# Dense experts of a two-layer block: first products two slots ahead, one high half copied by VectorE

## Chip, cores and metric

The kernel runs on the 8 cores of one Trainium2 chip; each core runs the same program on its own inputs and none waits for another. The metric is the device time of the slowest core in microseconds, as the median over runs. TensorE, VectorE, ScalarE, GpSimd and SyncE are PE, DVE, ACT, POOL and SP in the rows.

## What is computed

The reference is a block of two layers over 8192 tokens of width 128; each layer is attention over a context and a feed-forward part, both added to x through a tanh gate. The change lies in the first layer's feed-forward part, a dense mixture of eight experts and one shared one:

```python
logits = xf @ gate_weight.T
scores = jax.nn.softmax(logits, axis=-1).T
k = S * CAPACITY
vals, idx = jax.lax.top_k(scores.reshape(-1), k)
gate = jnp.zeros((Ee, S), x.dtype).at[idx // S, idx % S].add(vals)
h = jax.nn.gelu(jnp.einsum('sd,edf->esf', xf, W1) + b1[:, None, :], approximate=True)
y = jnp.einsum('esf,efd->esd', h, W2) + b2[:, None, :]
out = jnp.einsum('es,esd->sd', gate, y)
shared = jax.nn.gelu(xf @ Ws1 + bs1, approximate=True) @ Ws2 + bs2
```

The top-k runs over the scores of all 8192 tokens and 8 experts; a core then applies the experts to its own 1024 tokens.

## The kernel before

The program is a row of blocks, and each block ends for all engines before the next begins: constants, first attention (to 268 us), first feed-forward part (to 413 us), then the second layer. The change touches `first_ffn` and the two tiles WH and WL that `program` makes for it.

**Slots.** A core has two groups of 512 tokens (GO = 2), and nine experts with the shared one first. A slot n is expert q = n // 2 on group b = n % 2; there are 18 slots. The hidden width 512 lies in four chunks c of 128 (FC = 4). All products are made of halves in f16: a value is a high half and a low half (what is left), and a product is three matmuls. For a slot the engines do this:
- TensorE, `w1(n)` (L716): for each chunk three matmuls into the PSUM bank c. A chunk waits until the bank was read for slot n-1. The first slot of an expert also waits for that expert's low weight halves (`w_lo`).
- ScalarE, `gelus(n)` (L848): for each chunk a gelu in f32 (HS, L856) and the same gelu in f16 (HH, L858), the high half. Then `output` (L860) takes an earlier slot's result out of PSUM (YS), and behind the first slot of an expert `high_weights` (L839) makes the high halves of the next expert's weights (WH).
- GpSimd, `low(n)` (L890): HL = HS - HH in two instructions of two chunks each, each waiting for its high halves; behind the first slot of an expert `low_weights` (L885) makes the next expert's low halves (WL).
- TensorE, `w2(n)` (L737): for each chunk twelve matmuls of 128 columns into the bank of the result. Chunks 0 and 1 wait for GpSimd's first half of the slot, chunks 2 and 3 for the second.
- VectorE, `add(n)` (L1029): four instructions that add gate times result to XT.

**The search.** Beside it the threshold of the top-k is found by 15 rounds of a search by four. In a round VectorE counts against three trial values (`count`, L948), TensorE sums the counts over the partitions (`total`, L763), and VectorE makes the next trials (`step`, L954). Then VectorE makes the gates in a chain of 14 steps (`choose_1`, `choose_2`), with products of TensorE (`choose`) between, and TensorE turns them (`turn_gates`). Where TensorE does its part is fixed by chunk numbers: slot n has eight, 8n to 8n+3 behind the chunks of its W1 and 8n+4 to 8n+7 behind those of its W2. Round r comes at chunk 3 + 16r // 3: even slots have one, behind chunk 3, odd slots two, behind chunks 0 and 5, up to slot 9. `choose` is at chunk 82 (slot 10), `turn_gates` at 97 (slot 12).

**The order** is written out by hand. TensorE: `w1(0)`, then for each n `w1(n + 1)` and `w2(n)`. ScalarE: `gelus(n)`, `output(n - 1)`, weights. GpSimd: `low(n)`, weights. VectorE goes through the slots too; of slot n it does the rounds that TensorE has there, and the adds that AHEAD gives it. `copy_high(n)`, with which VectorE would make high halves instead of ScalarE, has nothing to do, as `by_vector` is empty. HS, HH, HL, WH and WL have two buffers each.

```python
def need_high(eng, n, c):
    need(eng, act_hi, highs(n, c))
    need(eng, copied, copies(n, c))
...
for n in range(SLOTS):
    q, b = part(n)
    low(n)
    if b == 0 and 2 <= q + 1 <= E0:
        low_weights(q + 1)
```

Of the kernel before, what the change touches and what calls it, by code (L numbers as in the profile page):

```python
# [17 lines left out]
TG = 512  # L18
# [573 lines left out]
def first_ffn(nc, sem, P, W, X, XH, XL, SC, STATS, WR, WH, WL, V, ins):  # L592


    with ExitStack() as ctx:
        def sb(name, shape, dt):
            return ctx.enter_context(nc.sbuf_tensor(name, shape, dt))

        HS = sb("HS", [128, 2, FC, TG], F32)
        HH = sb("HH", [128, 2, FC, TG], F16)  # L600
        HL = sb("HL", [128, 2, FC, TG], F16)
        YS = sb("YS", [128, LATE - GO, TPG, D], F32)
# [44 lines left out]
        choose_at = total_at[-1] + 5  # L647
        turn_at = choose_at + 15
        CHOOSE, TURN = choose_at // CHUNKS, turn_at // CHUNKS
        GATE_STEPS = 14  # L650

        def by_vector(n):

            return ()

# [60 lines left out]
        def _(pe):  # L716
            def w1(n):
                q, b = part(n)
                w = q % 2
                if b == 0:  # L720
                    pe.wait_ge(w_lo, q + 1)
                if q == 0:
                    pe.wait_ge(n_lo, b + 1)
                for c in range(FC):
                    need(pe, gelu_done, FC * (n - 1) + c + 1)
                    if n == 0 and c == 2:
                        pe.wait_ge(xt_out, GO)
                    if n and c not in by_vector(n - 1):
                        pe.wait_ge(act_hi, highs(n - 1, c))
                    wc = slice(128 * c, 128 * c + 128)  # L730
                    for k, (a, x) in enumerate(((WH, XH), (WL, XH), (WH, XL))):
                        last = nc.tensor.matmul(P[:, c, :], a[:, w, wc], x[:, group(b)],  # L732
                                                start=(k == 0), stop=(k == 2))
                    last.then_inc(h_done, 1)
                    between(CHUNKS * (n - 1) + c)

            def w2(n):  # L737
                q, b = part(n)
                w, u = q % 2, n % 2
                released(pe, n - 2)  # L740
                for c in range(FC):
                    need_high(pe, n, c)
                    pe.wait_ge(low_done, 2 * n + 1 + c // 2)
                    wc = slice(F0 + 128 * c, F0 + 128 * c + 128)
                    for j in range(TPG):
                        cols = slice(128 * j, 128 * j + 128)
                        for k, (h, a) in enumerate(((HH, WH), (HH, WL), (HL, WH))):
                            last = nc.tensor.matmul(BY[u][:, cols], h[:, u, c, cols], a[:, w, wc],  # L748
                                                    start=(c == 0 and j == 0 and k == 0),
                                                    stop=(c == FC - 1 and k == 2), skip_group_check=True)  # L750
# [50 lines left out]
            for b in range(GO):  # L801
# [15 lines left out]
        def _(act):  # L817
# [21 lines left out]
            def high_weights(q):  # L839
                act.wait_ge(w_loaded[q % 3], 16 * (q // 3) + 16)  # L840
                need(act, y_done, GO * (q - 1))
                nc.scalar.activation(WH[:, q % 2], WR[:, q % 3, 0:WC0], ACT.Copy).then_inc(w_hi, 1)

            def gelus(n):
                q, _ = part(n)
                u = n % 2
                for c in range(FC):
# [4 lines left out]
                    if c == 0:  # L852
                        need(act, y_done, n - 1)
                        need(act, low_done, 2 * (n - 1))
                        need(act, copied, copies(n - 2, FC - 1) if n >= 2 else 0)
                    nc.scalar.activation(HS[:, u, c, :], P[:, c, :], ACT.Gelu_apprx_tanh, bias=bias).then_inc(gelu_done, 1)  # L856
# [19 lines left out]
        def _(pool):  # L876
# [8 lines left out]
            def low_weights(q):  # L885
                pool.wait_ge(w_hi, q + 1)
                nc.gpsimd.tensor_tensor(WL[:, q % 2], WR[:, q % 3, 0:WC0], WH[:, q % 2],
                                        ALU.subtract).then_inc(w_lo, 1)

            def low(n):  # L890
                need(pool, y_done, n - 1)
                for half in range(2):
                    hs = slice(2 * half, 2 * half + 2)
                    need_high(pool, n, hs.stop - 1)
                    nc.gpsimd.tensor_tensor(HL[:, n % 2, hs], HS[:, n % 2, hs], HH[:, n % 2, hs],  # L895
                                            ALU.subtract).then_inc(low_done, 1)
# [12 lines left out]
        def _(dve):  # L909
# [44 lines left out]
            def step(r):  # L954
# [8 lines left out]
                dve.wait_ge(stepped, at + 2)  # L963
                nc.vector.scalar_tensor_tensor(out=trial[:], in0=offers[:, 0 if last else r + 1], scalar=piece[:],
                                               in1=thr[:, r % 2:r % 2 + 1].to_broadcast([128, 3]),
                                               op0=ALU.bitwise_or, op1=ALU.bitwise_or).then_inc(stepped, 1)
                nc.vector.tensor_tensor(thr[:, (r + 1) % 2:(r + 1) % 2 + 1], thr[:, r % 2:r % 2 + 1], piece[:],
                                        ALU.bitwise_or).then_inc(stepped, 1)
                dve.wait_ge(stepped, at + 4 if last else at + 3)

            def copy_high(n):
                u = n % 2
                for c in by_vector(n):
                    dve.wait_ge(gelu_done, FC * n + c + 1)
                    need(dve, y_done, n - 1)
                    need(dve, low_done, 2 * (n - 1))
                    nc.vector.tensor_copy(HH[:, u, c, :], HS[:, u, c, :]).then_inc(copied, 1)

# [68 lines left out]
            for n in range(SLOTS):  # L1047
                rounds = [r for r in range(ROUNDS) if total_at[r] // CHUNKS == n]
                if n + 1 < SLOTS and not rounds:
                    copy_high(n + 1)  # L1050
                for r in rounds:
                    step(r)
                    if r + 1 < ROUNDS:
                        count(r + 1)
                    if r == rounds[0]:
                        copy_high(n + 1)
                    if r + 1 == ROUNDS:
                        choose_1()
# [715 lines left out]
def program(nc, ins, out):  # L1774
    with ExitStack() as ctx:
# [26 lines left out]
        with ExitStack() as first_layer:  # L1802
# [85 lines left out]
```

## Time and profile before

| | |
|---|---|
| time, median of 3 runs | 553.87 us (552.78 to 556.92) |
| profiled execution | 555.17 us |
| its span on the slowest core (core 4) | 553.4 us |
| other cores' spans | 538.7 to 551.7 us |
| TensorE, VectorE, ScalarE, GpSimd busy | 82%, 71%, 62%, 62% of the span |
| TensorE's mean granted clock, core 4 | 0.888 |

The span goes from the first to the last instruction of a core. Busy shares are means over all stages; a clock of 1.00 in a row is TensorE at 2.4 GHz and 0.50 is 1.2 GHz. Times within the span are counted from its start, on core 4 unless a row is said to be another core's.

### The profile page before, as it was taken

How to read it: one execution, taken by the hardware profiler on the slowest of the kernel's cores; microseconds unless marked ns; L12 is line 12 of the kernel's file. 1: busy time of each engine (PE TensorE's matmuls, PEld its weight loads, DVE VectorE, ACT ScalarE, POOL GpSimd, SP SyncE). 2: the span in 40 equal slices, each digit the busy share in tenths (PEclk: the TensorE clock that was granted, in tenths of full speed). 3: DMA queues.
4: the chain of work that ended last, by engine and by line, in shares of the span. 5: the costliest groups of instructions: out<-in, count | busy, mean ns of one | idle time of the engine just before them, and what ended most of it. 6: DMA issues, size and time to landing. Idle time of an engine off the chain costs nothing. (4 is left out here: it accounts for less than half of the span.)

```text
span 553.4 us, 15004 instructions; the slowest of 8 cores (538.7 to 553.4 us)
## 1 busy us (share of the span) xinstructions
PE 454.1 (82%) x5876; PEld 293.7 (53%) x5876; DVE 390.5 (71%) x854; ACT 343.7 (62%) x631; POOL 341.0 (62%) x314
## 2 busy tenths in 40 slices
PE   1558999999989889977688989975993778899986
PEld 1223555555555545544345757643671366578864
DVE  5736999888889768886479887886234149357776
ACT  3346788877878667753497989854752336254453
POOL 2115888888878667864177878779630027078871
PEclk9977999999999989998799999986886657688888
DMA  4266665555565664320002111100001000399940
GB/s 110 76 166 197 161 169 163 169 164 158 154 142 148 172 167 122 97 61 2 24 8 71 40 39 40 40 0 1 1 11 31 20 1 1 54 146 173 146 119 19
DMA packets 39526, 49.60 MB, mean 90 GB/s; under 512 B 6184, under 2 KB 28512, under 8 KB 39456
## 3 DMA queue, kind: packets, MB, share of 16 engines
q1 hardware_dynamic: 32544, 42.35, 30.4%
q10 hardware_dynamic: 6912, 6.29, 4.8%
q8 instruction: 47, 0.77, 0.6%
q14 instruction: 23, 0.19, 0.1%
HBM read 39.57 MB, written 9.05 MB: 88 GB/s over the span
## 5 line engine op out<-in xcount | busy, mean ns | idle before, releaser
L895 POOL TENSOR_TENSOR HL<-HS,HH 128x1024 f16<-128x1024 f32 x36 | 85.9, 2387 | 25.7 <-ACT HH L858 24.2
L531 DVE TENSOR_REDUCE mx<-P 128x16 bf16<-128x1024 f32 x64 | 77.4, 1209 | 24.4 <-PE P L268 22.3
L470 POOL TENSOR_TENSOR zh<-ES 128x512 f32<-128x512 f32 x64 | 82.1, 1283 | 10.2 <-ACT ES L405 10.1
L405 ACT ACTIVATE ES<-P 128x1024 f32<-128x1024 f32 x64 | 65.5, 1024 | 9.8 <-PE P L278 9.6
L1512 POOL TENSOR_TENSOR f_ac<-f_au,CB 128x512 f32<-128x512 f32 x32 | 46.6, 1478 | 24.6 <-DMA CB<-c_dram 21.9
L748 PE MATMUL P<-WH,HH 128*128 128x128 f16 x288 | 52.6, 226 | 6.9 <-POOL HL L895 6.2
L856 ACT ACTIVATE HS<-P,WR 128x512 f32<-128x512 f32 x72 | 51.3, 712 | 7.1 <-PE P L732 6.9
L479 POOL TENSOR_TENSOR VV<-v,rz 128x256 f32<-128x256 f32 x64 | 39.7, 621 | 23.7 <-DVE rz L543 21.0
L748 PE MATMUL P<-WH,HL 128*128 128x128 f16 x288 | 52.7, 227 | 0.0
L748 PE MATMUL P<-WL,HH 128*128 128x128 f16 x288 | 52.7, 226 | 0.0
L858 ACT ACTIVATE HH<-P,WR 128x512 f16<-128x512 f32 x72 | 51.7, 718 | 0.0
L268 PE MATMUL P<-QM,KS 96*64 96x256 f16 x512 | 42.5, 289 | 9.9 <-DMA QM<-qk_scratch 5.1
L458 POOL TENSOR_TENSOR x<-xg,x 128x512 f16<-128x512 f32 x16 | 18.6, 1162 | 50.2 <-ACT x L352 48.6
L415 ACT ACTIVATE OH<-P 128x128 f16<-128x128 f32 x64 | 17.5, 274 | 48.7 <-PE P L294 41.9
L278 PE MATMUL P<-mx,w_minus 128*128 128x512 bf16 x128 | 40.4, 399 | 6.6 <-DVE mx L531 6.2
L294 PE MATMUL P<-ES,VV 128*32 128x64 f32 x2048 | 43.2, 225 | 1.1 <-issue 1.0
L1613 DVE TENSOR_TENSOR f_hl<-f_ac,f_hh 128x512 fp32r<-128x512 f32 x32 | 31.6, 1001 | 16.5 <-ACT f_hh L1461 16.3
L537 DVE TENSOR_REDUCE zz<-zh 128x16 f32<-128x512 f32 x64 | 42.9, 670 | 0.0
L268 PEld LDWEIGHTS P<-QM,KS 96*64 96x64 f16 x512 | 24.3, 113 | 33.4 <-issue 22.0
L1453 ACT ACTIVATE f_silu<-P 128x512 f32<-128x512 f32 x34 | 20.3, 598 | 34.2 <-PE P L1388 30.7
L294 PEld LDWEIGHTS P<-ES,VV 128*32 128x32 f32 x2048 | 32.5, 111 | 8.8 <-issue 2.0
L748 PEld LDWEIGHTS P<-WH,HH 128*128 128x128 f16 x288 | 30.0, 104 | 9.7 <-issue 7.8
(332 smaller groups left out, 1374.1 us busy)
## 6 DMA issues: line engine op xcount, KB each, us to landing
qk_scratch<-qk SPq DMA_DIRECT2D x32, 256.0 KB, 4.0
CB<-c_dram SPq DMA_DIRECT2D x32, 256.0 KB, 12.1
QM<-qk_scratch SPq DMA_DIRECT2D x192, 32.0 KB
KS<-qk_scratch ACTq DMA_DIRECT2D x48, 128.0 KB
WR<-in_experts SPq DMA_DIRECT2D x9, 514.5 KB, 4.1
xg<-in_xT SPq DMA_DIRECT2D x16, 256.0 KB, 4.5
cg<-in_ctxT SPq DMA_DIRECT2D x16, 256.0 KB, 4.7
WR<-in_experts SPq DMA_DIRECT2D x8, 384.0 KB, 4.0
```

What stands on the lines that cost most here:

```text
L268: last = nc.tensor.matmul(S[n % 2][64 * hh:64 * hh + 64, u, 256 * half:256 * half + 256], KS[:, p, g, c0:c0 + 64], QM[:, p, g, :, c0:c0 + 64],
L278: last = nc.tensor.matmul(S[n % 2][:, u, :].rearrange("p (h l) -> p h l", l=L), W["minus"][:], mx[:, n % 2, HB * u:HB * u + HB].unsqueeze( ...
L294: last = nc.tensor.matmul(BO[b][32 * jq:32 * jq + 32, L * u:L * u + L], VV[:, b, u, jq, hg:hg + 2].rearrange("p g e d -> p (g e d)"), ES[: ...
L405: nc.scalar.activation(ES[:, n % ERING], s, ACT.Exp, scale=DH ** -0.5 / WSCALE ** 2).then_inc(exped, 1)
L470: nc.gpsimd.tensor_tensor(zh[:, n % ZRING], e[:, :, 0:L // 2], e[:, :, L // 2:L], ALU.add).then_inc(halved, 1)
L531: nc.vector.tensor_reduce(mx[:, n % 2], S[n % 2].rearrange("p u (h l) -> p (u h) l", l=L), AX.X, ALU.max).then_inc(maxed, 1)
L537: nc.vector.tensor_reduce(zz[:, b], zh[:, n % ZRING], AX.X, ALU.add).then_inc(summed, 1)
L748: last = nc.tensor.matmul(BY[u][:, cols], h[:, u, c, cols], a[:, w, wc], start=(c == 0 and j == 0 and k == 0), stop=(c == FC - 1 and k == ...
L856: nc.scalar.activation(HS[:, u, c, :], P[:, c, :], ACT.Gelu_apprx_tanh, bias=bias).then_inc(gelu_done, 1)
L858: nc.scalar.activation(HH[:, u, c, :], P[:, c, :], ACT.Gelu_apprx_tanh, bias=bias).then_inc(act_hi, 1)
L895: nc.gpsimd.tensor_tensor(HL[:, n % 2, hs], HS[:, n % 2, hs], HH[:, n % 2, hs], ALU.subtract).then_inc(low_done, 1)
L1512: nc.gpsimd.tensor_tensor(ac[:, n % RC, :], au[:, n % RA, :], CB[:, m % RB, k % CQ, :], ALU.mult).then_inc(weighted, 1)
```

## The change

1. `AHEAD0 = 2`: TensorE does `w1(0)` and `w1(1)` first, then for each n `w1(n + 2)` and `w2(n)`. The chunk numbers of W1 go with it: slot n's chunks 8n to 8n+3 are now behind W1 of slot n+2. HS, HH, HL, WH and WL have three buffers, and what waits for a buffer to be free waits for a slot one earlier. ScalarE's `output` is two slots behind.
2. `by_vector` gives VectorE the high half of chunk 3 in slots 0 to 14. `copy_high(n + 1)` stands behind the last round of slot n, or, where the slot has no round, at its beginning.
3. In `step` the two instructions with two tensors as operands become tensor_scalar, with the second value as a scalar of each partition.
4. `turn_gates` goes from chunk 97 to 103 (the end of slot 12), and the adds of slots 2 to 15 are spread over VectorE's slots 13 to 16 as 4, 4, 4, 2 instead of over 14 to 16 as 5, 5, 4.

```diff
+AHEAD0 = 2
...
-        HS = sb("HS", [128, 2, FC, TG], F32)
+        HS = sb("HS", [128, AHEAD0 + 1, FC, TG], F32)
...
-        turn_at = choose_at + 15
+        turn_at = choose_at + 21
...
         def by_vector(n):
-            return ()
+            return (FC - 1,) if n <= TURN + 2 else ()
...
-        AHEAD = {TURN + 2: range(GO, GO + 5), TURN + 3: range(GO + 5, LATE - 4), TURN + 4: range(LATE - 4, LATE)}
+        AHEAD = {TURN + 1: range(GO, GO + 4), TURN + 2: range(GO + 4, GO + 8), TURN + 3: range(GO + 8, LATE - 2),
+                 TURN + 4: range(LATE - 2, LATE)}
...
-                    between(CHUNKS * (n - 1) + c)
+                    between(CHUNKS * (n - AHEAD0) + c)
...
-            w1(0)
+            for n in range(AHEAD0):
+                w1(n)
             for n in range(SLOTS):
-                if n + 1 < SLOTS:
-                    w1(n + 1)
+                if n + AHEAD0 < SLOTS:
+                    w1(n + AHEAD0)
...
-                need(act, y_done, GO * (q - 1))
-                nc.scalar.activation(WH[:, q % 2], WR[:, q % 3, 0:WC0], ACT.Copy).then_inc(w_hi, 1)
+                need(act, y_done, GO * (q - 2))
+                nc.scalar.activation(WH[:, q % 3], WR[:, q % 3, 0:WC0], ACT.Copy).then_inc(w_hi, 1)
...
-                output(n - 1)
+                output(n - AHEAD0)
...
-                nc.vector.scalar_tensor_tensor(out=trial[:], in0=offers[:, 0 if last else r + 1], scalar=piece[:],
-                                               in1=thr[:, r % 2:r % 2 + 1].to_broadcast([128, 3]),
-                                               op0=ALU.bitwise_or, op1=ALU.bitwise_or).then_inc(stepped, 1)
-                nc.vector.tensor_tensor(thr[:, (r + 1) % 2:(r + 1) % 2 + 1], thr[:, r % 2:r % 2 + 1], piece[:],
+                nc.vector.tensor_scalar(trial[:], offers[:, 0 if last else r + 1], piece[:], thr[:, r % 2:r % 2 + 1],
+                                        ALU.bitwise_or, ALU.bitwise_or).then_inc(stepped, 1)
+                nc.vector.tensor_scalar(thr[:, (r + 1) % 2:(r + 1) % 2 + 1], thr[:, r % 2:r % 2 + 1], piece[:], None,
                                         ALU.bitwise_or).then_inc(stepped, 1)
...
-                if n + 1 < SLOTS and not rounds:
-                    copy_high(n + 1)
                 for r in rounds:
                     step(r)
                     if r + 1 < ROUNDS:
                         count(r + 1)
-                    if r == rounds[0]:
+                    if r == rounds[-1]:
                         copy_high(n + 1)
                     if r + 1 == ROUNDS:
                         choose_1()
                         choose_2()
+                if n + 1 < SLOTS and not rounds:
+                    copy_high(n + 1)
```

VectorE's queue before, from the second round of slot 1 to the first of slot 2: "reached", "piece" and "trial" are the steps of a round, cmp_ and cnt the counts, XT an add.

```order
L958 TENSOR_SCALAR reached,digit<-P 128x3 [waits totalled]
L961 TENSOR_SCALAR piece<-digit 128x1 [waits stepped]
L964 SCALAR_TENSOR_TENSOR trial<-offers,piece,thr 128x3 [waits stepped]
L967 TENSOR_TENSOR thr<-thr,piece 128x1
L951 TENSOR_SCALAR cmp_,cnt<-SC,trial 128x512 [waits totalled,stepped]
L951 TENSOR_SCALAR cmp_,cnt<-SC,trial 128x512 x2
L1042 SCALAR_TENSOR_TENSOR XT<-P,w_gf,XT 128x128 [waits xt_out,y_done]
```

The same place now:

```order
L963 TENSOR_SCALAR reached,digit<-P 128x3 [waits totalled]
L966 TENSOR_SCALAR piece<-digit 128x1 [waits stepped]
L969 TENSOR_SCALAR trial<-offers,piece,thr 128x3 [waits stepped]
L971 TENSOR_SCALAR thr<-thr,piece 128x1
L956 TENSOR_SCALAR cmp_,cnt<-SC,trial 128x512 [waits totalled,stepped]
L956 TENSOR_SCALAR cmp_,cnt<-SC,trial 128x512 x2
L981 CAST HH<-HS 128x512 [waits gelu_done]
L1046 SCALAR_TENSOR_TENSOR XT<-P,w_gf,XT 128x128 [waits xt_out,y_done]
```

The cast of slot 2's high half stands behind the three counts of this round.

GpSimd's queue before, the halves of slots 0 to 2, the weights of expert 2 and the first half of slot 3:

```order
L895 TENSOR_TENSOR HL<-HS,HH 128x1024 [waits act_hi] x4
L895 TENSOR_TENSOR HL<-HS,HH 128x1024 [waits act_hi,y_done]
L895 TENSOR_TENSOR HL<-HS,HH 128x1024 [waits act_hi]
L887 TENSOR_TENSOR WL<-WR,WH 128x1024 [waits w_hi]
L895 TENSOR_TENSOR HL<-HS,HH 128x1024 [waits act_hi,y_done]
```

And now:

```order
L900 TENSOR_TENSOR HL<-HS,HH 128x1024 [waits act_hi]
L900 TENSOR_TENSOR HL<-HS,HH 128x1024 [waits h_copied,act_hi] x5
L891 TENSOR_TENSOR WL<-WR,WH 128x1024 [waits w_hi]
L900 TENSOR_TENSOR HL<-HS,HH 128x1024 [waits h_copied,act_hi,y_done]
L900 TENSOR_TENSOR HL<-HS,HH 128x1024 [waits h_copied,act_hi]
```

The queue is the same; every half but the first now names VectorE's copies (h_copied) among what it waits for.

## Rows read from the trace of the kernel before

**Rows 1.** Busy time by stretches, core 4: PE, PEld, DVE, ACT, POOL; clock; DMA

```profile
300.00:320.00 20.00, 18.57 (x214) 13.61 (x211) 16.89 (x60) 17.43 (x30) 15.93 (x9) 1.00 0.18 54
```

**Rows 2.** Timeline of TensorE: start, duration (L732 W1, L748 W2, L765 total, L786 bias)

```profile
301.57 0.38 PE L732 MATMUL P<-XH,WH 128*128 128x512 f16 x1
...
306.35 0.22 PE L748 MATMUL P<-WH,HL 128*128 128x128 f16 x1
306.57 0.39 PE L765 MATMUL P<-cnt,w_ones 128*128 128x3 f32 x2
306.81 0.22 PE L748 MATMUL P<-WH,HH 128*128 128x128 f16 x1
...
354.57 0.38 PE L732 MATMUL P<-XH,WH 128*128 128x512 f16 x1
...
357.16 0.22 PE L748 MATMUL P<-WH,HH 128*128 128x128 f16 x1
...
359.84 0.38 PE L732 MATMUL P<-XH,WH 128*128 128x512 f16 x1
...
371.77 0.38 PE L732 MATMUL P<-XH,WH 128*128 128x512 f16 x1
...
388.38 2.39 PE L786 MATMUL P<-gt,b_rows 8*128 8x512 f32 x4
...
409.73 0.24 PE L748 MATMUL P<-WH,HL 128*128 128x128 f16 x1
```

**Rows 3.** The trial's line (ns min/median/max), then VectorE's timeline of one round

```profile
L964 DVE SCALAR_TENSOR_TENSOR trial<-offers,piece,thr x15: 222/1581/2117, 285.7 to 345.6; 128x3 int32<-128x3 int32 x15
...
306.99 0.16 DVE L958 TENSOR_SCALAR_CACHE_REDUCE reached<-P 128x3 f32<-128x3 f32 x1 [0.48 <-PE P L765]
...
307.38 0.22 DVE L964 SCALAR_TENSOR_TENSOR trial<-offers,piece,thr 128x3 int32<-128x3 int32 x1
...
309.65 0.08 DVE L951 DVE_READ_ACCUMULATOR cmp_<-SC,trial 128x1 f32 x1
```

**Rows 4.** Timeline of GpSimd

```profile
284.25 2.13 POOL L895 TENSOR_TENSOR HL<-HS,HH 128x1024 f16<-128x1024 f32 x1 [0.18 <-ACT HH L858]
...
309.97 2.13 POOL L887 TENSOR_TENSOR WL<-WR,WH 128x1024 f16<-128x1024 f32 x1 [0.21 <-ACT WH L842]
```

**Rows 5.** Timeline of ScalarE, the first two gelus

```profile
279.44 0.69 ACT L856 ACTIVATE HS<-P,WR 128x512 f32<-128x512 f32 x1
280.02 0.68 ACT L858 ACTIVATE HH<-P,WR 128x512 f16<-128x512 f32 x1
```

**Rows 6.** Timeline of VectorE and GpSimd: two casts of the copy's form

```profile
276.40 0.43 DVE L922 CAST XH<-HS 128x512 f16<-128x512 f32 x1
...
276.91 1.16 POOL L900 TENSOR_TENSOR XL<-HS,XH 128x512 f16<-128x512 f32 x1 [5.89 <-DVE XH L922]
...
277.46 0.89 DVE L922 CAST XH<-HS 128x512 f16<-128x512 f32 x1
```

**Rows 7.** Core 0 by stretches of 1 us behind its first stall (columns of rows 1)

```profile
365.00:366.00 1.00, 1.00 (x6) 0.57 (x4) 0.26 (x1) 0.00 (x0) 1.00 (x1) 0.50 0.00 0
...
368.00:369.00 1.00, 1.00 (x16) 1.00 (x15) 1.00 (x5) 0.99 (x3) 0.00 (x0) 0.82 0.00 0
```

**Rows 8.** Timeline of VectorE in the choice: the scan and a step

```profile
350.64 1.22 DVE L1006 TENSOR_TENSOR_SCAN cmp_<-w_one_row,P 128x512 f32<-128x512 f32 x1 [0.79 <-PE P L770]
351.90 0.69 DVE L1007 TENSOR_REDUCE whole<-P 128x8 f32<-128x512 f32 x1
```

**Rows 9.** Timelines of TensorE and VectorE, and GpSimd's line: the stalls

```profile
365.37 1.87 PE L779 MATMUL P<-w_ident,gates 128*8 128x128 f32 x8 [4.07 <-DVE gates L1019]
...
368.55 11.62 DVE L1042 SCALAR_TENSOR_TENSOR XT<-YS,gates,XT 128x128 f32<-128x128 f32 x44
...
382.30 0.27 PE L748 MATMUL P<-WH,HH 128*128 128x128 f16 x1 [6.22 <-POOL HL L895]
...
L895 POOL TENSOR_TENSOR HL<-HS,HH x36: 2115/2129/11098, 281.9 to 406.0; 128x1024 f16<-128x1024 f32 x36
```

More of the change, by code:

```diff
@@ L597, in sb @@
             return ctx.enter_context(nc.sbuf_tensor(name, shape, dt))
-        HS = sb("HS", [128, 2, FC, TG], F32)
-        HH = sb("HH", [128, 2, FC, TG], F16)
-        HL = sb("HL", [128, 2, FC, TG], F16)
+        HS = sb("HS", [128, AHEAD0 + 1, FC, TG], F32)
+        HH = sb("HH", [128, AHEAD0 + 1, FC, TG], F16)
+        HL = sb("HL", [128, AHEAD0 + 1, FC, TG], F16)
         YS = sb("YS", [128, LATE - GO, TPG, D], F32)
@@ L718, in w1 @@
                 q, b = part(n)
-                w = q % 2
+                w = q % 3
                 if b == 0:
@@ L734, in w1 @@
                     last.then_inc(h_done, 1)
-                    between(CHUNKS * (n - 1) + c)
+                    between(CHUNKS * (n - AHEAD0) + c)
             def w2(n):
                 q, b = part(n)
-                w, u = q % 2, n % 2
+                w, u, v = q % 3, n % 2, n % (AHEAD0 + 1)
                 released(pe, n - 2)
@@ L747, in w2 @@
                         for k, (h, a) in enumerate(((HH, WH), (HH, WL), (HL, WH))):
-                            last = nc.tensor.matmul(BY[u][:, cols], h[:, u, c, cols], a[:, w, wc],
+                            last = nc.tensor.matmul(BY[u][:, cols], h[:, v, c, cols], a[:, w, wc],
                                                     start=(c == 0 and j == 0 and k == 0),
@@ L852, in gelus @@
                     if c == 0:
-                        need(act, y_done, n - 1)
-                        need(act, low_done, 2 * (n - 1))
-                        need(act, copied, copies(n - 2, FC - 1) if n >= 2 else 0)
+                        last = n - AHEAD0 - 1
+                        need(act, y_done, last + 1)
+                        need(act, low_done, 2 * (last + 1))
+                        need(act, copied, copies(last, FC - 1) if last >= 0 else 0)
                     nc.scalar.activation(HS[:, u, c, :], P[:, c, :], ACT.Gelu_apprx_tanh, bias=bias).then_inc(gelu_done, 1)
@@ L886, in low_weights @@
                 pool.wait_ge(w_hi, q + 1)
-                nc.gpsimd.tensor_tensor(WL[:, q % 2], WR[:, q % 3, 0:WC0], WH[:, q % 2],
+                nc.gpsimd.tensor_tensor(WL[:, q % 3], WR[:, q % 3, 0:WC0], WH[:, q % 3],
                                         ALU.subtract).then_inc(w_lo, 1)
             def low(n):
-                need(pool, y_done, n - 1)
+                u = n % (AHEAD0 + 1)
+                need(pool, y_done, n - AHEAD0)
                 for half in range(2):
@@ L894, in low @@
                     need_high(pool, n, hs.stop - 1)
-                    nc.gpsimd.tensor_tensor(HL[:, n % 2, hs], HS[:, n % 2, hs], HH[:, n % 2, hs],
+                    nc.gpsimd.tensor_tensor(HL[:, u, hs], HS[:, u, hs], HH[:, u, hs],
                                             ALU.subtract).then_inc(low_done, 1)
@@ L971, in copy_high @@
             def copy_high(n):
-                u = n % 2
+                u = n % (AHEAD0 + 1)
                 for c in by_vector(n):
                     dve.wait_ge(gelu_done, FC * n + c + 1)
-                    need(dve, y_done, n - 1)
-                    need(dve, low_done, 2 * (n - 1))
+                    need(dve, y_done, n - AHEAD0)
+                    need(dve, low_done, 2 * (n - AHEAD0))
                     nc.vector.tensor_copy(HH[:, u, c, :], HS[:, u, c, :]).then_inc(copied, 1)
@@ L1808, in program @@
             WR = of_first("WR", [128, 3, RC0], F32)
-            WH = of_first("WH", [128, 2, WC0], F16)
-            WL = of_first("WL", [128, 2, WC0], F16)
+            WH = of_first("WH", [128, 3, WC0], F16)
+            WL = of_first("WL", [128, 3, WC0], F16)
             with ExitStack() as early:
```

2 lines of the change are left out of this document (1 added, 1 removed).

## The prediction

> **What bounds the kernel now.** I read the page first: five busy engines, and a chain that ended last which begins only in the second layer, because every stage ends for all engines together. So the stage of the change, the first experts, is read by itself: what it loses or gains goes into the time one to one. Then the busy time by stretches: between 300 and 320 us TensorE, VectorE, ScalarE and GpSimd are each busy for 15.9 to 18.6 of 20 us [rows 1], so none is the bound by share, and the order of the waits must decide. Then TensorE in order of time: the W1 of slot 4 starts at 301.57 and that of slot 12 at 354.57, so two slots take 53.0 / 4 = 13.25 us; a whole W1 takes 357.16 - 354.57 = 2.59 us, a whole W2 359.84 - 357.16 = 2.68, and a total of the search pushed in between 306.41 (306.35 and one step of 0.06) and 306.81, which is 0.40 [rows 2]. Two slots with three totals are then 2 x 5.27 + 1.2 = 11.7 us of TensorE's work: 1.5 us of 13.25 are waits.
>
> Those waits come from the search. VectorE's round: total at 306.57, "reached" at 306.99, trial at 307.38, last count read at 309.73 [rows 3]. That is 0.42 + 2.74 us when the trial takes 0.22; but its median is 1.58 and its longest 2.12; what makes it wait is, by the casts of [rows 6], an instruction of GpSimd that runs at the time. Three such rounds in two slots, at 3.2 to 5 us each, are 10 to 15 us: the search sets the pace now. GpSimd needs four halves and one weight split of 2.13 each in two slots, 10.7 us and the small gaps between them [rows 4].
>
> **The search step.** The trial gets one tensor operand. If it then no longer waits for GpSimd, up to 1.36 us of each of 15 rounds (1.58 - 0.22) goes. That is the gain that the change could have: the 1.5 us of waits in two slots. Bounds of the new trial are 0.22 and 2.12 us [rows 3]. I take 0.2, since in the order below GpSimd mostly stands idle when a trial comes. The other new step has one element a row; I cost it like the old.
>
> **The copy and where it stands.** ScalarE loses 15 second gelus of 0.57 us (280.02 - 279.44, [rows 5]), 8.6 us, but is not what anyone waits for then; no gain. VectorE gets 15 casts. The two casts of this form took 0.43 us beside an idle GpSimd, and 0.89 where one was running until 278.07 [rows 6]: 0.43 plus up to 2.2 of wait. I take 0.43, as GpSimd will be waiting for the cast.
>
> For the place is what counts. VectorE copies the high half of slot n+1 after the last search round of slot n, behind its three counts. Slots 1, 3, 5, 7, 9 have their last round after W2's second chunk. GpSimd's second half of slot n+1 waits for that copy; behind it in GpSimd's queue stands the low half of the next expert's weights; and TensorE wants that at its very next W1, because W1 is now two slots ahead and no longer one. Between the total and this W1 TensorE has half a W2 to do. Before, nothing on this path came from VectorE.
>
> The loop of two slots, from the start of W1 of an even slot (times from [rows 2 to 4, 6]): TensorE goes W1 2.59, total 0.40, W2 2.68, first chunk of W1, total, the rest of W1 (2.59 + 0.40 together), half of W2 1.34: 10.0 us, then the third total. From this total: 0.42 to "reached", 2.74 to the last count, 0.43 cast, 0.18 until GpSimd starts (the idle before the half at 284.25), 2.13 half, 2.13 weights: 8.1 us with a step between. Together 18.1. TensorE has 1.7 us of work in the last 8.1 and idles 6.4. ScalarE, the other halves and the rounds before are done in time: count of the second round 9.5 against 10.0, first half of the next slot 10.8 against 13.2.
>
> A stall of that length costs clock. In core 0 the clock granted has fallen from 2.4 to 1.2 GHz (0.50) when TensorE works again in the slice of 365 us, behind the stall of 4 us for the gates, and is back only within that of 368 (0.82) [rows 7]: some 4.2 us from the first work on, of which half is lost, 2.1 us. All of it lies in the loop's 10.0. So 20.2 us, where 13.25 are now. Bounds: 0, should the clock hold, and 2.1.
>
> Sum. (1) Start: TensorE now does W1 of slot 2 ahead of the first W2, and this waits for 14 gelus, 279.44 + 13 x 0.57 + 0.6 = 287.5; then 0.65 + 0.40 + 2.68 + 2.99 + 1.34 = 8.1 to the total of slot 1, and 8.1 on: W1 of slot 4 at 303.7, against 301.57: +2.1. (2) Slots 4 to 12: three loops of 20.2, and one without counts (the last round has none, -2.0) of 18.2: 78.8 against 53.0: +25.8. (3) The choice: W1 of slot 12 to W1 of slot 14, now 371.77 - 354.57 = 17.2. VectorE copies for slot 11 only behind the whole choice. At half clock the product that the scan needs is done at 5.5; the scan 1.26, nine steps at 0.73 and the gates are 8.3 beside an idle GpSimd [rows 8], to 13.8; three casts to 14.9; half of slot 11 to 17.0, slot 12's two to 21.4, weights 23.6: +6.4. The stall of 4.07 us for the gates that is there now [rows 9] goes, since they are made long before they are turned; these waits come in its place. (4) The end: W1 of slot 14 to the last W2, now 409.79 - 371.77 = 38.0. After: W1 at half clock 4.7, W2 2.7, gates turned 0.9, copied 1.3, cast 0.3: 9.9. Then the adds follow in one run, as their inputs have long been there, whatever slot they are put in: 48 x 0.264 (11.62 / 44) = 12.7. Now such a run of 44 starves one half of GpSimd for 11.1 us, and TensorE idles 6.22 [rows 9]; it will be slot 14's second half, and the weights of the last expert stand behind it: 22.6 + 2.1 + 2.1 = 26.9. W1 4.7, bias about 2 (2.39 now, [rows 2]), W2 2.7, W1 2.6, three W2 8.0: 47.0: +9.0.
>
> 2.1 + 25.8 + 6.4 + 9.0 = 43.3 us on the profiled execution of 555.2 us (span 553.4): 598.5. The median of the runs is 553.9, so 597.
>
> Rings of three cost nothing: same instructions, and the buffers they free (weights, gelu outputs) are waited for less.
>
> **Rivals.** (a) Not slower: the copies land early and GpSimd sets the pace, with 5 x 2.13 + 2 x 0.43 + 0.5 of gaps = 12.0 for two slots: 1.2 x 4 = 5 less, and the 4.07 stall with its clock (6) gone too: 543 us. For it: busy shares allow it. Against: it decides from the count of the even slot's copy being done by 10.8 in the loop, and it ends at 13.2 since the total stands behind half of a W2 in TensorE's order. (b) Late copies, but the clock holds through these stalls (six times 2.1: -12.6), or GpSimd gets in between the adds (-10): 584 to 587. Against: core 0's shorter stall lost the clock, and the one run of adds let nothing in. (c) The trial still waits for GpSimd: casts show that one tensor operand is no protection [rows 6]. In the loop only the second round meets a running half, and its count then comes about 0.9 late: 4 x 0.9, 601 us. For 128x3 no row shows it. The Trainium skill, SBUF — State Buffer, section Who interferes with whom, says that tensor_scalar too can take the pair of ports that VectorE and GpSimd share, and the one who comes second waits for the whole instruction; the casts of [rows 6] agree, and by that rule (c) holds. (d) Waits cancel with gains: no change, 554.
>
> **Chances.** Forecast 0.66; (c) 0.15; (b) 0.12; (a) 0.04; (d) 0.03. A change of under 1% is about what a measurement here can't tell from none: faster 0.04, same 0.03, slower 0.93. The range takes in (b)'s and (c)'s times, with some 6 us for what I mis-size in (3) and (4) on top: 583 to 607.
>
> **What would show it.** TensorE idle some 6 us before the first W1 matmul of slots 4, 6, 8, 10 and 12, released by the weight split of GpSimd; GpSimd idle before the second half of even slots, released by the cast; granted clock 0.50 after each; trial at about 0.2 us; 20 us between the W1 of even slots; a run of some 48 adds. I am wrong if W1 of slots 6 to 10 starts without a wait, or if two slots take under 14 us.

## The result, and the profile after

| | before | after |
|---|---|---|
| time, median of 4 runs each | 554.0 us (552.78 to 556.92) | 596.49 us (594.39 to 599.38) |
| ratio, 95% interval | | 1.076 (1.072 to 1.080) |
| profiled execution, slowest core | 555.17 us, span 553.4 | 596.98 us, span 595.3 |
| VectorE, ScalarE, GpSimd busy in all | 390.5, 343.7, 341.0 us | 395.4, 335.3, 341.6 us |

The change makes the kernel 7.6% slower. The engines' work is nearly the same; what is added is waiting. From its first W1 to its last product, the stage took 130.9 to 134.9 us on the eight cores and now takes 172.0 to 174.1. In some executions of any kernel here the four cores of one die show a lower clock throughout and take longer; ratios leave these out, and where all runs of a kernel were so, only its median is given.

The page's groups of the changed kernel show where two engines wait now (busy, mean ns | idle before, what ended it). GpSimd's idle time before its halves was 25.7 us and ended by ScalarE; now VectorE's copy ends it. TensorE's wait before W1 is new.

```profile
L900 POOL TENSOR_TENSOR HL<-HS,HH 128x1024 f16<-128x1024 f32 x36 | 87.2, 2437 | 66.2 <-DVE HH L981 61.6
L734 PE MATMUL P<-XH,WH 128*128 128x512 f16 x72 | 31.9, 443 | 38.8 <-POOL WL L891 34.6
```

TensorE's timeline after (core 0; W1 is L734, a total L767, W2 L750): W1 of slots 4 and 6 with the third of the totals between, W1 of slots 12 and 14, and the last stall.

```profile
312.55 0.61 PE L734 MATMUL P<-XH,WH 128*128 128x512 f16 x1 [6.09 <-POOL WL L891]
...
324.98 0.39 PE L767 MATMUL P<-cnt,w_ones 128*128 128x3 f32 x2 [0.90 <-DVE cmp_ L956]
...
332.94 0.61 PE L734 MATMUL P<-XH,WH 128*128 128x512 f16 x1 [6.21 <-POOL WL L891]
...
392.45 0.61 PE L734 MATMUL P<-XH,WH 128*128 128x512 f16 x1 [4.44 <-POOL WL L891]
...
416.05 0.61 PE L734 MATMUL P<-XH,WH 128*128 128x512 f16 x1 [4.84 <-POOL WL L891]
...
453.31 0.26 PE L750 MATMUL P<-WH,HH 128*128 128x128 f16 x1 [8.21 <-POOL HL L900]
```

Two slots take 332.94 - 312.55 = 20.39 us, where [rows 2] gave 13.25. Follow the stall back from 332.94 through VectorE's timeline and then GpSimd's:

```profile
321.83 0.97 DVE L969 TENSOR_SCALAR trial<-offers,piece,thr 128x3 int32<-128x3 int32 x1
...
325.40 0.16 DVE L963 TENSOR_SCALAR_CACHE_REDUCE reached<-P 128x3 f32<-128x3 f32 x1 [0.48 <-PE P L767]
...
325.79 0.29 DVE L969 TENSOR_SCALAR trial<-offers,piece,thr 128x3 int32<-128x3 int32 x1
...
328.12 0.08 DVE L956 DVE_READ_ACCUMULATOR cmp_<-SC,trial 128x1 f32 x1
328.12 0.42 DVE L981 CAST HH<-HS 128x512 f16<-128x512 f32 x1
```

```profile
320.64 4.23 POOL L900 TENSOR_TENSOR HL<-HS,HH 128x1024 f16<-128x1024 f32 x2 [6.07 <-DVE HH L981]
328.69 2.12 POOL L900 TENSOR_TENSOR HL<-HS,HH 128x1024 f16<-128x1024 f32 x1 [3.82 <-DVE HH L981]
330.76 2.12 POOL L891 TENSOR_TENSOR WL<-WR,WH 128x1024 f16<-128x1024 f32 x1
```

From the third total at 324.98 the chain runs without a gap: round, cast, half, weight split, W1. GpSimd stood idle 3.82 us before the half with nothing to do but wait for the cast. The stall also costs clock, as [rows 7] had it; core 0 by stretches of 1 us:

```profile
332.00:333.00 1.00, 0.06 (x1) 0.07 (x2) 0.00 (x0) 0.00 (x0) 1.00 (x2) 0.50 0.00 0
...
336.00:337.00 1.00, 1.00 (x4) 0.35 (x3) 0.00 (x0) 0.99 (x3) 0.00 (x0) 0.56 0.00 0
337.00:338.00 1.00, 1.00 (x13) 0.82 (x12) 0.18 (x3) 1.00 (x2) 0.00 (x0) 1.00 0.00 0
```

TensorE works again at 332.94, and at 0.50, which is 1.2 GHz, until about 336.9: 3.9 us, of which half is lost.

### The profile page after: what moved, and what is told of

Same layout as the page of the kernel before. It is cut to its first block and busy times, and to the rows that moved or that the text cites. A ratio compares the mean times of both kernels' runs of the same rounds, so it can differ in the third digit from the quotient of the medians.

```text
span 595.3 us, 15050 instructions; the slowest of 8 cores (583.4 to 595.3 us)
## 1 busy us (share of the span) xinstructions
PE 453.7 (76%) x5876; PEld 283.8 (48%) x5876; DVE 395.4 (66%) x869; ACT 335.3 (56%) x616; POOL 341.6 (57%) x314
## 5 line engine op out<-in xcount | busy, mean ns | idle before, releaser
L900 POOL TENSOR_TENSOR HL<-HS,HH 128x1024 f16<-128x1024 f32 x36 | 87.2, 2437 | 66.2 <-DVE HH L981 61.6
L532 DVE TENSOR_REDUCE mx<-P 128x16 bf16<-128x1024 f32 x64 | 77.3, 1209 | 28.9 <-PE P L269 26.9
L471 POOL TENSOR_TENSOR zh<-ES 128x512 f32<-128x512 f32 x64 | 82.1, 1282 | 11.3 <-ACT ES L406 11.2
L734 PE MATMUL P<-XH,WH 128*128 128x512 f16 x72 | 31.9, 443 | 38.8 <-POOL WL L891 34.6
L750 PE MATMUL P<-WH,HH 128*128 128x128 f16 x288 | 50.7, 222 | 11.3 <-POOL HL L900 11.3
L269 PE MATMUL P<-QM,KS 96*64 96x256 f16 x512 | 43.3, 294 | 13.2 <-DMA QM<-qk_scratch 6.9
L750 PE MATMUL P<-WL,HH 128*128 128x128 f16 x288 | 50.7, 222 | 0.0
L750 PE MATMUL P<-WH,HL 128*128 128x128 f16 x288 | 50.7, 222 | 0.0
L1617 DVE TENSOR_TENSOR f_hl<-f_ac,f_hh 128x512 fp32r<-128x512 f32 x32 | 35.5, 1120 | 11.5 <-ACT f_hh L1465 11.5
L862 ACT ACTIVATE HH<-P,WR 128x512 f16<-128x512 f32 x57 | 40.7, 714 | 0.0
L1457 ACT ACTIVATE f_silu<-P 128x512 f32<-128x512 f32 x34 | 20.4, 599 | 30.1 <-PE P L1392 28.1
## 6 DMA issues: line engine op xcount, KB each, us to landing
CB<-c_dram SPq DMA_DIRECT2D x32, 256.0 KB, 11.3
```

The lines of the kernel that those rows point to most:

```text
L269: last = nc.tensor.matmul(S[n % 2][64 * hh:64 * hh + 64, u, 256 * half:256 * half + 256], KS[:, p, g, c0:c0 + 64], QM[:, p, g, :, c0:c0 + 64],
L471: nc.gpsimd.tensor_tensor(zh[:, n % ZRING], e[:, :, 0:L // 2], e[:, :, L // 2:L], ALU.add).then_inc(halved, 1)
L532: nc.vector.tensor_reduce(mx[:, n % 2], S[n % 2].rearrange("p u (h l) -> p (u h) l", l=L), AX.X, ALU.max).then_inc(maxed, 1)
L750: last = nc.tensor.matmul(BY[u][:, cols], h[:, v, c, cols], a[:, w, wc], start=(c == 0 and j == 0 and k == 0), stop=(c == FC - 1 and k == ...
L900: nc.gpsimd.tensor_tensor(HL[:, u, hs], HS[:, u, hs], HH[:, u, hs], ALU.subtract).then_inc(low_done, 1)
L1617: nc.vector.tensor_tensor(hl[:, n % RH, :], product(n), hh[:, n % RH, :].bitcast(F32), ALU.subtract).then_inc(lo, 1)
```

## Experiments

Each starts from the changed kernel (its line numbers) or, where said, from the one before. Times are medians of all runs; ratios are to the kernel before, run beside each experiment (552.83 to 554.59 us). The change itself was not run again beside them, so where a difference to its 596.49 us is small, the stage in the profiled executions decides.

**1. Without the copies.**

```diff
-            return (FC - 1,) if n <= TURN + 2 else ()
+            return ()
```

> Left out of the change: VectorE's copies (ScalarE makes all high halves again); W1 two slots ahead, rings of three and the new search step stay. Theory A (GpSimd's second half waits for a copy that stands behind three counts, the weight split waits behind that half, and W1 two slots ahead wants the weights at once): the stall of 6.2 us before W1 of slots 4 to 12 is gone, two slots take 12.0 to 13.3 us, the time is 540 to 557. Theory B (two slots ahead is itself the harm, since half a W2 stands between a total and the W1 that follows): two slots still take 18 us or more, the time is 580 or more. Theory C (VectorE's share for the copies): as A here, but not in the next kernel.

556.99 us, ratio 1.007 (1.005 to 1.010). Theory B falls: with W1 two slots ahead and no copy the stalls are gone, and W1 of slot 4 to W1 of slot 12 takes 359.74 - 304.62 = 55.1 us against 79.9. So the copies are some 38 to 40 of the 42.5 us (596.49 - 556.99 is 39.5; against the kernel before, 42.5 falls to 4.2). But two slots take 13.7 us, above the 12.0 to 13.3 expected, and this kernel is no faster than the one before. Core 7: W1 of slots 8 and 10; the trial, by its line (ns min/median/max) and once in VectorE's timeline; the weights that GpSimd splits beside that trial and, later, beside the adds; and W1 of slot 16.

```profile
332.25 0.38 PE L734 MATMUL P<-XH,WH 128*128 128x512 f16 x1
...
345.91 0.38 PE L734 MATMUL P<-XH,WH 128*128 128x512 f16 x1
...
396.45 0.61 PE L734 MATMUL P<-XH,WH 128*128 128x512 f16 x1 [10.62 <-POOL WL L891]
```

```profile
L969 DVE TENSOR_SCALAR trial<-offers,piece,thr x15: 733/1621/1825, 295.5 to 359.0; 128x3 int32<-128x3 int32 x15
...
340.82 1.33 DVE L969 TENSOR_SCALAR trial<-offers,piece,thr 128x3 int32<-128x3 int32 x1
```

```profile
340.13 2.00 POOL L891 TENSOR_TENSOR WL<-WR,WH 128x1024 f16<-128x1024 f32 x1
...
381.39 15.01 POOL L891 TENSOR_TENSOR WL<-WR,WH 128x1024 f16<-128x1024 f32 x1
```

The new trial waits as the old one did: it ends at 342.15, and GpSimd's instruction at 342.13. The Trainium skill (SBUF — State Buffer, Who interferes with whom) says that whoever comes second to the shared ports waits for the whole instruction, and names tensor_scalar among the operations that can take them; the trace agrees, with 1.33 us here and 1.62 at the median. In the changed kernel the median is 0.29 only because GpSimd mostly stands idle there. At the end a run of 48 adds starves the last weights for 15.0 us.

**2. The copy ahead of the rounds.**

```diff
+                if n + 1 < SLOTS:
+                    copy_high(n + 1)
                 for r in rounds:
...
-                    if r == rounds[-1]:
-                        copy_high(n + 1)
...
-                if n + 1 < SLOTS and not rounds:
-                    copy_high(n + 1)
```

> The copy of slot n+1 stands at the beginning of VectorE's slot n, ahead of its rounds, not behind the last one; all else as in the change. Theory A (the place of the copy): second halves no longer wait for it, two slots take 12 to 14 us, the time is within 8 us of the kernel without copies (540 to 560). Theory B (two slots ahead is the harm): 580 or more. Theory C (the copies themselves, by VectorE's time or the waits they cause, are the harm): 575 or more, with the kernel without copies at 557 or less.

565.31 us, ratio 1.022 (1.019 to 1.026). The place is most of the harm: 31 us come back. It missed the upper end of 560 by 5 us, and is 8 us over the kernel without copies. Of these only 1.5 lie in the loops: W1 of slot 4 to slot 12 takes 56.6 us, and the cast now stands ahead of a round, whose trial waits up to 2.0 us. The other 7.8 lie between W1 of slot 12 and W1 of slot 14, 20.8 us against 13.0: the copy of slot 11 still stands behind the whole choice of the gates, and GpSimd waits 11.73 us for it. So it is the place again (both lines of core 6):

```profile
L969 DVE TENSOR_SCALAR trial<-offers,piece,thr x15: 288/1746/2000, 294.1 to 360.5; 128x3 int32<-128x3 int32 x15
...
373.38 6.51 POOL L900 TENSOR_TENSOR HL<-HS,HH 128x1024 f16<-128x1024 f32 x3 [11.73 <-DVE HH L981]
```

**3. The new step alone, in the kernel before.**

```diff
-                nc.vector.scalar_tensor_tensor(out=trial[:], ...
+                nc.vector.tensor_scalar(trial[:], ...
```

> The kernel before with the search step of one tensor operand alone. The trial took 1.58 us at the median before and 0.29 after. If that wait was the 1.5 us by which two slots were above TensorE's 11.7: two slots go from 13.25 to about 12.0, the time to 546 to 549. If another wait comes last in its place (ScalarE's or GpSimd's), 552 to 556, with the trial's median at 0.3 all the same. If the trial still waits for GpSimd in one round of each loop, its longest is 1 to 2 us.

554.69 us, ratio 1.002 (0.998 to 1.006): nothing. The trial's line there reads 287/1576/2119 ns, where [rows 3] had 222/1581/2117. The time is that of the second case, but not by its reason: no other wait took over, the trial itself waits as before. What was read as its new size, 0.29 us, was GpSimd standing idle in the changed kernel.

**4. Late copies, but W1 one slot ahead.**

```diff
-AHEAD0 = 2
+AHEAD0 = 1
```

> The changed kernel with W1 one slot ahead (AHEAD0 = 1, rings of two) and the copies behind the last round. Theory A: the copy is as late as in the change, but W1 of the odd slot and the first half of the even slot's W2, 5.7 us of work, lie between the total and the second half that waits for the copy, and the weights are wanted a slot later: stalls of 0 to 2 us a loop, two slots 13 to 15.5 us, the time 550 to 568. Theory C (a late copy is dear wherever W1 stands): two slots 18 us or more, 580 or more.

562.18 us, ratio 1.019 (1.014 to 1.023). Theory A: the same late copy costs 9 us here (562.18 beside 552.83) and 42.5 two slots ahead; the four loops take 59.9 to 61.6 us on the eight cores, where the kernel before takes 53.0 and the change 79.9. It is the meeting of the two that is dear. On core 1 the weights are hardly waited for, and the total for 2.55 us:

```profile
324.07 0.39 PE L734 MATMUL P<-XH,WH 128*128 128x512 f16 x1 [0.50 <-POOL WL L891]
...
330.86 0.39 PE L767 MATMUL P<-cnt,w_ones 128*128 128x3 f32 x2 [2.55 <-DVE cmp_ L956]
...
338.86 0.39 PE L734 MATMUL P<-XH,WH 128*128 128x512 f16 x1 [0.51 <-POOL WL L891]
```

**5. The weights ahead of the half that waits.**

```diff
                                             ALU.subtract).then_inc(low_done, 1)
+                    q, b = part(n)
+                    if half == 0 and b == 0 and 2 <= q + 1 <= E0:
+                        low_weights(q + 1)
```

> GpSimd's order alone is changed: the weight split of the next expert stands between the two halves of an even slot, ahead of the half that waits for VectorE's late copy. Theory A (the chain copy, half, weights, W1): W1 of slots 4 to 12 starts without a wait; the second half of W2 comes 0 to 1 us late; then the search is what is left, with rounds of about 4.5 us, since GpSimd works beside the trials again: two slots 13.5 to 15.5 us, the time 555 to 570. Rival (the copy's lateness costs the same through W2, as HH and HL of the slot are late anyway): two slots above 17 us, 580 or more.

559.87 us, ratio 1.008 (1.003 to 1.013). One instruction of GpSimd moved past one other, with every copy as late as before, takes 36.6 us off. This pins the chain: what cost was that the weights stood behind the waiting half. On core 0 the W1 of slots 10 and 12 wait 0.15 and 0.29 us, 13.71 apart:

```profile
346.16 0.39 PE L734 MATMUL P<-XH,WH 128*128 128x512 f16 x1 [0.15 <-POOL WL L891]
...
359.87 0.39 PE L734 MATMUL P<-XH,WH 128*128 128x512 f16 x1 [0.29 <-POOL WL L891]
```

**6. The old step in the changed kernel** (experiment 3 the other way).

> The changed kernel with the old search step (two tensor operands). If one tensor operand is no protection against GpSimd, the old form waits in the same round of each loop and nowhere else: the trial about 0.22 us where GpSimd stands and 1 to 2 us where it runs, the time that of the change, 594 to 600. If the new form does protect: 605 or more, with two slots at 22 us.

594.67 us, ratio 1.072 (1.062 to 1.083), as the change. The trial's line shows 0.22 where GpSimd stands and 1.51 where it runs, for the old form too; only the second round of each loop waits:

```profile
L969 DVE SCALAR_TENSOR_TENSOR trial<-offers,piece,thr x15: 222/223/1514, 300.3 to 388.7; 128x3 int32<-128x3 int32 x15
```

**7. TensorE kept at work through four stalls.**

```diff
+                if b == 0 and 2 <= q <= 5:
+                    for k in range(24):
+                        nc.tensor.matmul(P[:, 7, :], WH[:, (q - 1) % 3, 0:128], XH[:, group(0)], start=True, stop=True)
                 if b == 0:
                     pe.wait_ge(w_lo, q + 1)
```

> Added to the change: 24 matmuls of 512 columns without a reader, ahead of TensorE's wait for the weights at slots 4, 6, 8 and 10, so that TensorE is at work through 5.1 us of each stall of 6.2. If the stalls cost 2.0 us each of clock on top of their length (W1 at 0.50 behind them): the granted clock stays at 1.00 in W1 of these slots, W1 takes 2.6 us and not 4.7, two slots 18.4 us and not 20.4, four times: 588 (586 to 591). If the clock falls for another reason or W1's speed is not on the path: 595 to 599.

587.45 us, ratio 1.059 (1.052 to 1.067): 9.0 us less than the change, with work added; 7.8 of it lie between W1 of slot 4 and of slot 12 (72.1 us, where the change took 79.9). Core 7 (L724 are the added matmuls): 351.48 - 332.97 = 18.5 us for two slots, W1 at 0.39 a matmul and not 0.61.

```profile
332.97 0.39 PE L737 MATMUL P<-XH,WH 128*128 128x512 f16 x1 [1.05 <-POOL WL L894]
...
345.09 5.34 PE L724 MATMUL P<-XH,WH 128*128 128x512 f16 x24
351.48 0.39 PE L737 MATMUL P<-XH,WH 128*128 128x512 f16 x1 [1.05 <-POOL WL L894]
```

So the clock's share of a loop is 20.4 - 18.5 = 1.9 us, where 2.1 were predicted.

**8. The adds held.**

```diff
                 for m in AHEAD.get(n, ()):
+                    need(dve, low_done, min(2 * n + 4, 2 * SLOTS))
                     add(m)
```

> Added to the change: in slots 13 to 16 VectorE starts its adds only when GpSimd has done both halves of the next slot, so that the 56 adds come as three runs of 16 and one of 8 and not as one. If one run starves GpSimd's last half (W2 idle 8.2 us, clock 2 us behind it): the stall shrinks to 4 us or less, the time 586 to 592. If the adds end last whatever their place (they then stand behind the last W2): 595 to 602.

590.8 us, ratio 1.066 (1.059 to 1.073), 5.7 less than the change. But the hold did not split the run as intended. GpSimd got its halves done between the first adds, so that the condition was met when VectorE came to it: 48 adds still came as one, and only the last 8 waited. The first half of slot 17 took 11.20 us beside them and the stall shrank from 8.21 to 6.64 us, not to 4 or less; in the change these were 56 adds and 12.78 us. Eight adds less (8 x 0.264 = 2.1 us) shorten the half by 1.6, which fits the theory, but runs of 16 were not tested. Nor is the gain 5.7 us: the stage takes 171.0 to 173.6 us against 172.0 to 174.1, about 1 us less, and the rest lies outside the stage, where this edit changes nothing. Core 7, VectorE, GpSimd and TensorE:

```profile
425.07 21.90 DVE L1046 SCALAR_TENSOR_TENSOR XT<-YS,gates,XT 128x128 f32<-128x128 f32 x48 [2.31 <-POOL HL L900]
...
437.75 11.20 POOL L900 TENSOR_TENSOR HL<-HS,HH 128x1024 f16<-128x1024 f32 x1 [2.22 <-issue]
...
449.10 0.27 PE L750 MATMUL P<-WH,HH 128*128 128x128 f16 x1 [6.64 <-POOL HL L900]
```

**9. Three trials of one value a row, in the kernel before.**

```diff
-                nc.vector.scalar_tensor_tensor(out=trial[:], ...
+                for k in range(3):
+                    nc.vector.tensor_scalar(trial[:, k:k + 1], offers[:, 0 if last else r + 1, k:k + 1], piece[:],
+                                            thr[:, r % 2:r % 2 + 1], ALU.bitwise_or, ALU.bitwise_or).then_inc(stepped, 1)
```

> The kernel before with the three trial values made by three instructions of one value a row, not by one of three. The step on thr, one value a row, took 0.20 us at the least, the median and the most, beside GpSimd too, where the trial's median was 1.6 us. If size is what makes the trial wait: each of the three takes 0.2 us, a round about 3.6 us and not 4.6, the search no longer sets the pace, two slots go from 13.25 to 12.0 to 12.5 us (GpSimd's 12.0 is next), the time to 546 to 550. If an instruction of one value a row waits too when it comes first: 552 to 558, and the first of the three takes over 1 us.

552.81 us, ratio 0.996 (0.990 to 1.002). The trial no longer waits (its line, 45 instructions, none over 0.28 us), and yet the time is the same: a miss. Below the line: W1 of slots 8 and 10 on core 2, then on core 5; and the stretch 296 to 346 us on both (TensorE's busy time first, the granted clock third from the end).

```profile
L965 DVE TENSOR_SCALAR trial<-offers,piece,thr x45: 263/266/274, 291.3 to 352.2; 128x1 int32<-128x1 int32 x45
```

```profile
321.04 0.38 PE L732 MATMUL P<-XH,WH 128*128 128x512 f16 x1
...
332.37 0.38 PE L732 MATMUL P<-XH,WH 128*128 128x512 f16 x1
...
333.19 0.44 PE L732 MATMUL P<-XH,WH 128*128 128x512 f16 x1
...
346.33 0.44 PE L732 MATMUL P<-XH,WH 128*128 128x512 f16 x1
```

```profile
296.00:346.00 50.00, 49.77 (x555) 36.58 (x553) 41.12 (x160) 48.01 (x82) 45.92 (x23) 1.00 0.16 45
...
296.00:346.00 50.00, 50.00 (x490) 37.26 (x489) 37.39 (x157) 43.38 (x73) 40.66 (x20) 0.81 0.13 43
```

The wait is gone on every core: two slots take 11.33 us on core 2, with TensorE at work for 49.8 of 50 us. On cores 4 to 7 the granted clock of this stretch is 0.81, a value between its two levels of 0.50 and 1.00, and two slots take 13.14 us. The slowest core gains nothing. In the kernel before, all eight cores had 1.00 in the same stretch; core 5:

```profile
296.00:346.00 50.00, 44.49 (x492) 32.07 (x490) 42.57 (x139) 44.37 (x75) 40.59 (x20) 1.00 0.15 44
```

The Trainium skill (TensorE: Matmul & The Clock Gate, Seeing it yourself) tells of a limiter of current that takes the four cores of a die together to 13/16 of 2.4 GHz, 0.8125. The trace agrees in the value and in the four cores of one die; cores 0 to 3, with the same work, stayed at 1.00 in this run.

**10 and 11. The pieces put together**, two slots ahead (experiment 1 with the steps of 9 and the hold of 8) and one slot ahead (experiment 9 with the change's later `turn_at`, its spread of adds, and these held until GpSimd has done the slot).

> The change without its copies (W1 two slots ahead, rings of three), with three trials of one value a row, and with the adds of slots 13 to 16 held until GpSimd has done the next slot. Against the kernel without copies (557): two slots 12.0 to 12.5 and not 13.7 us, -6; the stall of 10.6 us for the last weights shrinks by half, -5 to -6: 543 to 548. If the trial waits all the same, or the adds only move their stall: 552 to 558.

> The kernel before (W1 one slot ahead) with three trials of one value a row, gates turned at the later place of the change, its spread of adds, and these adds held until GpSimd has done the slot. Two slots 12.0 to 12.5 us (-4 to -5), the stall of 4.07 us for the gates and its clock gone (-5), the adds' stall halved (-3): 540 to 546. If two slots ahead is worth something by itself once no copy is late, the kernel two ahead is faster than this one by 3 us or more; if it is worth nothing they agree within 3 us.

547.9 us (545.51 to 558.83, 11 runs) and 548.77 us (545.87 to 553.2, 8 runs), beside 553.55 for the kernel before. Two slots take 11.3 us on core 2 of the one and core 3 of the other, and between 300 and 340 us the clock is 1.00 on cores 0 to 3 and 0.81 on cores 4 to 7 in both. Whether W1 stands one or two slots ahead makes no difference that these runs show. Experiment 10 came out at the upper end of its 543 to 548. Experiment 11 missed its 540 to 546 by 3 us, most likely for the reason of 9: its stage takes 118.0 to 118.3 us on cores 0 to 3 and 125.9 to 126.1 on cores 4 to 7.

**12. A pause put back.** Experiment 11 with two more small instructions in each search step, into a tile without a reader.

```diff
+                for k in range(2):
+                    nc.vector.tensor_scalar(spare[:, k:k + 1], offers[:, r, k:k + 1], piece[:],
+                                            thr[:, r % 2:r % 2 + 1], ALU.bitwise_or, ALU.bitwise_or).then_inc(stepped, 1)
```

> The kernel e11_one_ahead_best with two more small instructions (128x1, into a spare tile without a reader) in each search step, 0.37 us a round. Without them TensorE is busy 99% between 300 and 340 us, and on cores 4 to 7 the granted clock of this stretch is 0.81: two slots take 11.33 us on cores 0 to 3 and 13.15 on cores 4 to 7. If the clock falls there because TensorE has no pause (before, it was busy 89% and at 1.00 on all cores), the pauses of about 0.3 us a round bring two slots to 12.2 to 12.5 us on all cores at 1.00, the two dies come within 1% of each other, and the time falls to 543 to 547. If these cores lose the clock whatever TensorE's pauses: 0.81 and 13.1 to 13.5 us there still, 548 to 552.

546.93 us (544.31 to 572.84, 6 runs), ratio 0.985 (0.980 to 0.991): 1.5% faster than the kernel before. On core 5 TensorE now pauses 0.26 to 0.31 us before most totals. Core 2 and core 5 between 300 and 340 us, and W1 of slots 6 and 8 on core 5:

```profile
300.00:340.00 40.00, 37.83 (x423) 27.50 (x421) 34.81 (x152) 36.61 (x62) 34.31 (x17) 1.00 0.13 41
...
300.00:340.00 40.00, 37.19 (x413) 27.07 (x412) 35.40 (x153) 36.22 (x62) 34.15 (x17) 1.00 0.17 53
```

```profile
322.40 0.38 PE L734 MATMUL P<-XH,WH 128*128 128x512 f16 x1
...
334.45 0.38 PE L734 MATMUL P<-XH,WH 128*128 128x512 f16 x1
```

All eight cores have 1.00, two slots take 12.05 us on cores 2 and 5, a little under the 12.2 to 12.5 expected, and the dies' median spans are 540.1 and 539.8. That is what the pauses would do, but that they did it is not shown: experiment 12 ran on another chip than 9 to 11, and no kernel without the pauses ran on that chip. The other traces do not settle it. In experiment 9 core 4 has 0.81 from 300 to 346 us and 0.99 from 350 to 355, with TensorE at work all the time in both. And in the profiled execution of the kernel before, core 4 has 0.81 between 500 and 550 us, in the second layer, which no edit here touches and where TensorE does pause:

```profile
500.00:550.00 50.00, 46.78 (x172) 35.95 (x170) 37.48 (x44) 24.13 (x42) 34.98 (x24) 0.81 0.62 117
```

So what takes the clock of these cores stays open. That 12 is faster than 11 is not shown either: the medians are 0.3% apart and from different chips.

## Why the prediction was right, and where its steps missed

- **The chain** (total, counts, cast, half, weights, W1): right, link by link, from 324.98 to 332.94: 7.96 us where 8.1 were worked out. Experiment 5 cuts it at one link, 1 at another, 4 gives TensorE work beside it; each takes back 34 us or more.
- **(1) Start.** From the first W1 to that of slot 4: 312.55 - 286.49 = 26.1 us, against 301.57 - 278.2 = 23.4: +2.7, predicted +2.1.
- **(2) Slots 4 to 12.** 392.45 - 312.55 = 79.9, predicted 78.8. The loop is 20.4 (predicted 20.2), the last one 18.75 (18.2).
- **The trial's size and rival (c).** "I take 0.2" missed. Alone it costs 0.29, and beside GpSimd it waits: 0.97 at 321.83, 1.58 in the second round of the other loops, and 0.90 us of TensorE's wait before each third total. That is rival (c)'s effect, in the round that it named. Its 601 us did not come, since other terms were too large: in the loops mainly the total, which by an estimate costs (11.33 - 2 x 5.27) / 3 = 0.26 us in experiment 9, not 0.40, and the clock, 1.9 and not 2.1; and behind them the end.
- **(3) The choice.** W1 of slot 12 to slot 14: 416.05 - 392.45 = 23.6, as predicted, and by the path that was worked out: GpSimd starts slot 11's half at 407.40, 14.95 us in (14.9), released by the copy behind the choice. The stall for the gates went.
- **(4) The end** is the mis-sized term: 457.4 - 416.05 = 41.4 us, where 47.0 were worked out. The 38.0 that it was set against was too long as well: it is core 4's, whose clock was 0.76 between 380 and 415 us before the change; core 0, at 0.92, took 406.1 - 370.85 = 35.3. So the end costs +6.1 and not +9.0. The run of adds came (56, where 48 were counted), but the half that it starved was the first of the last slot, 17, and not slot 14's second. GpSimd was already at work, and its half of slot 14, the last weights and four more halves went through; TensorE lost 8.21 us, once:

```profile
425.28 25.90 DVE L1046 SCALAR_TENSOR_TENSOR XT<-YS,gates,XT 128x128 f32<-128x128 f32 x56
```

```profile
425.50 2.14 POOL L900 TENSOR_TENSOR HL<-HS,HH 128x1024 f16<-128x1024 f32 x1 [3.14 <-DVE HH L981]
427.59 2.05 POOL L891 TENSOR_TENSOR WL<-WR,WH 128x1024 f16<-128x1024 f32 x1
429.60 8.58 POOL L900 TENSOR_TENSOR HL<-HS,HH 128x1024 f16<-128x1024 f32 x4
440.39 14.86 POOL L900 TENSOR_TENSOR HL<-HS,HH 128x1024 f16<-128x1024 f32 x2 [2.21 <-issue]
```

- **The sum.** Core 0 in both executions: 2.7 + 26.9 + 6.3 + 6.1 = 42.0 us between the first W1 and the last W2, predicted 43.3; the medians of the runs differ by 42.5. That the forecast of 597 lies within 1 us of the 596.49 is partly luck: the start and the loops were sized 0.6 and 1.1 us too short, and the end 5.6 too long, of which its baseline on core 4 took 2.7 back. Core 4, then core 0, before the change (TensorE's busy time first, the granted clock third from the end):

```profile
380.00:415.00 35.00, 31.64 (x280) 23.34 (x281) 10.21 (x29) 19.47 (x31) 21.07 (x10) 0.76 0.01 4
...
380.00:415.00 35.00, 31.27 (x288) 21.92 (x288) 11.77 (x31) 20.48 (x33) 19.50 (x10) 0.92 0.06 17
```

- **The other rivals.** (a) would have needed early copies; experiment 2 made them early and came to 565, not to 543, as trials still wait for GpSimd and the copies behind the choice are still late. (b) is half true in the adds, where GpSimd did get in; experiment 7 shows that the clock did not hold.

## What to carry to other kernels

Before a producer is moved to another engine, look at what stands behind the consumer in its queue: the half that waited was harmless, the weights behind it were not. Moving a first product earlier shortens the time in which its inputs may be late. When the last wait in a stage is gone, look at the granted clock of every core before counting the gain.

## What the runs showed of the hardware that was not expected

- Instructions of one value a row did not wait for GpSimd (experiment 9: 0.26 to 0.28 us, 45 of 45, with GpSimd at work for 45.9 of 50 us on core 2), while those of three values did, with one tensor operand (up to 2.1 us) or two.
- VectorE's adds and GpSimd's subtractions do not share evenly. Between GpSimd's instructions at 425 to 438 us one add went through each time (the longest 2.24 us); then GpSimd stood idle for 2.21 us, and its next half took 12.8 us beside the adds. Idle time is not what decides: the weight split of experiment 1 at 381.39 came with none before it, and took 15.0 us beside 48 adds. What does decide stays open.
- With TensorE free of waits, cores 4 to 7 ran at 0.81 through the whole stretch and cores 0 to 3 at 1.00 (experiments 9 to 11); with pauses of about 0.3 us at most totals all eight ran at 1.00 (experiment 12), but on another chip.
